# Two graph convolutions on transposed tiles with direct window gathers, and node rows regrouped to 2 KB runs

**Trace summary.** The page is one execution under the profiler, slowest core; times in us unless marked ns, Lnnn a source line. Parts: engine busy times, 40 slices in busy tenths (PEclk is TensorE's granted clock), DMA queues, the critical chain, the costliest instruction groups (busy, mean ns, idle before and its releaser), DMA issues. The chain is left out here.

```text
span 5859.2 us, 90989 instructions
## 1 busy us (share of the span) xinstructions
PE 4529.5 (77%) x21932; PEld 3279.1 (56%) x21932; DVE 3309.6 (56%) x10756; ACT 2218.4 (38%) x5226; POOL 2678.2 (46%) x2931
## 2 busy tenths in 40 slices
PE   2888858888629894998999998999799844444776
PEld 2666646667415552655444446777688833333665
DVE  4444426666602227999455553333366679996666
ACT  0222214444201112333555554555322246664444
POOL 2553026510037761222222226555477766664776
PEclk9889978898857776999999998999899955555667
DMA  2666437765392225555444444555588856664555
GB/s 55 173 173 155 116 110 212 217 174 153 110 124 57 57 50 168 166 163 152 128 145 144 145 131 144 161 163 162 149 263 262 263 153 173 174 175 120 157 158 150
DMA packets 1326295, 894.15 MB, mean 153 GB/s; under 512 B 175268, under 2 KB 1246024, under 8 KB 1325699
## 3 DMA queue, kind: packets, MB, share of 16 engines
q1 hardware_dynamic: 1132564, 632.09, 39.2%
q0 software_dynamic: 88848, 206.30, 12.9%
q10 hardware_dynamic: 104544, 51.92, 3.2%
HBM read 591.33 MB, written 311.29 MB: 154 GB/s over the span
## 5 line engine op out<-in xcount | busy, mean ns | idle before, releaser
L1632 POOL DMA_INDIRECT ga_win<-scratch_big,c_idx x392 | 372.0, 949 | 245.7 <-issue 96.4
L1632 POOL DMA_INDIRECT gc_win<-scratch_big,c_idx x392 | 374.4, 955 | 202.2 <-issue 97.9
L1632 POOL DMA_INDIRECT gb_win<-scratch_big,c_idx x392 | 372.3, 950 | 125.2 <-issue 112.1
L1632 POOL DMA_INDIRECT po_win<-scratch_big,c_idx x392 | 371.7, 948 | 124.3 <-issue 113.4
L913 DVE SCALAR_TENSOR_TENSOR sage_acc<-sage_acc,c_keep,sage_pagg 128x520 f32<-128x520 f32 (+1 forms) x200 | 150.3, 751 | 416.4 <-PE sage_pagg L1056 383.0
L2067 PE MATMUL ga_prow<-c_wg,ga_h1T 128*128 128x256 f32 x1568 | 354.6, 379 | 1.8 <-ACT ga_outb L2108 1.7
L2981 POOL TENSOR_TENSOR ff_small<-ff_small,ff_half_pow 128x4 f32<-128x4 f32 x98 | 98.7, 1007 | 540.2 <-DVE ff_small L2949 540.2
L2067 PEld LDWEIGHTS ga_prow<-c_wg,ga_h1T 128*128 128x128 f32 x1568 | 297.8, 190 | 84.3 <-issue 48.8
L1056 PE MATMUL sage_pagg<-sage_win,sage_onehot 128*128 128x130 f32 (+1 forms) x1600 | 249.8, 306 | 120.8 <-DMA sage_win<-scratch_msg 63.2
L1809 POOL TENSOR_TENSOR at_sumT<-at_outT,at_xT 128x512 f32<-128x512 f32 x98 | 125.5, 1280 | 460.4 <-ACT at_outT L1879 460.4
L1056 PEld LDWEIGHTS sage_pagg<-sage_win,sage_onehot 128*128 128x128 f32 x1600 | 231.4, 222 | 127.4 <-issue 70.8
(11 more groups left out here) (538 smaller groups left out, 12592.6 us busy)
## 6 DMA issues: line engine op xcount, KB each, us to landing
sage_tile<-in_x SPq DMA_DIRECT2D x204, 256.0 KB, 3.5
scratch_big<-ga_outb SPq DMA_DIRECT2D x98, 512.0 KB, 3.5
gb_rin<-scratch_big SPq DMA_DIRECT2D x98, 512.0 KB, 4.8
at_win<-scratch_msga SPq DMA_DIRECT2D x392, 68.5 KB, 1.9
sage_win<-scratch_msgx SPq DMA_DIRECT2D x408, 65.5 KB
sage_win<-scratch_msg SPq DMA_DIRECT2D x408, 64.0 KB
sage_tile<-scratch_h SPq DMA_DIRECT2D x102, 256.0 KB, 3.3
scratch_h<-sage_outb ACTq DMA_DIRECT2D x99, 256.0 KB, 2.4
```

Source lines behind the costliest of these rows:

```text
L1632: pool.indirect_dma_start(out=win[:, k, b, :], out_offset=None, in_=table, in_offset=bass.IndirectOffsetOnAxis(ap=idx[:, at:at + 1], axis= ...
```

**Starting point.**

| | us |
|---|---|
| time, median of 3 | 5867.99 (5862.74 to 5874.48) |
| the profiled execution's own time | 5860.85 |
| its span | 5859.2 |
| TensorE busy | 4529.5 (77%) |
| VectorE busy | 3309.6 (56%) |
| ScalarE busy | 2218.4 (38%) |
| GpSimd busy | 2678.2 (46%) |
| mean granted TensorE clock | 0.841 |

**Computes.**

```python
def sage_conv(x, src, dst, W_l, b_l, W_r, n_nodes):
    msg = x[src]
    agg = segment_sum(msg, dst)
    mean = agg / maximum(cnt, 1.0)[:, None]
    return mean @ W_l.T + b_l + x @ W_r.T
...
h = relu(sage_conv(x, ...W1...)); out = sage_conv(h, ...W2...)
x = layernorm(x + out)
...
h = relu(bn(conv(x, W0, b0)))         # gcn: A_norm (x W) + b, self loops in A_norm
h = relu(bn(conv(h, W1, b1)))
x = layernorm(x + log_softmax(conv(h, Wl, bl)))
x = layernorm(x + relu(segment_mean(x[src], dst) @ W + b))
```

**Change tried.** Both SAGE stages are rewritten in the manner of the pooling stage: windows are gathered from a copy of the rows in DRAM straight into SBUF, the sums come out transposed, and the node features are loaded transposed (x transposed by the host, h written both transposed and in rows). The window phase moves ahead of them, and the metadata loads of each tile, which the edge stage made, are now made in SAGE 1. The copy of x into the gather table is started at the beginning of the program. All node rows in DRAM are ordered so that the four rows which a partition holds of a tile lie together, and the gather's indices are turned to that order. The window phase writes its metadata in longer runs. The second GCN stage writes a second, scaled copy of its rows, and the third adds it by a product with the identity in PSUM instead of by VectorE. The removed conv_phase is left out below.

```diff
-def rows_at(dram, node):
-
-    return dram[ds(node, TILE), :].rearrange("(b p) f -> p b f", p=P)
-
-
 def rows_tile(dram, t):
-    return rows_at(dram, t * TILE)
+
+    return dram[t * TILE:(t + 1) * TILE, :].rearrange("(p b) f -> p b f", b=NB)
+
+
+def row_of_node(V, link, row, node, part):
+
+    link(V.tensor_scalar(row, node, 9, 9, ALU.logical_shift_right, ALU.logical_shift_left))
+    link(V.tensor_scalar(part, node, 127, 2, ALU.bitwise_and, ALU.logical_shift_left))
+    link(V.tensor_tensor(row, row, part, ALU.add))
+    link(V.tensor_scalar(part, node, 7, 3, ALU.logical_shift_right, ALU.bitwise_and))
+    link(V.tensor_tensor(row, row, part, ALU.add))
...
+            half = NODES // 2
+            act.dma_start(C.big[0:B1, :], A.x[0:B1, :]).then_inc(C.copied, 16)
+            for n in range(2):
+                act.dma_start(C.big[B1 + n * half:B1 + (n + 1) * half, :], A.x[n * half:(n + 1) * half, :]).then_inc(C.copied, 16)
...
-            sp.dma_start(C.emeta[EROWS:EROWS + OV * P, :].rearrange("(o p) c -> p o c", p=P), ov_rows[:, :, :]).then_inc(stored, 16)
+            sp.wait_ge(ov_ready, 4)
+            for h, (o, n) in enumerate(((0, P), (P, OV - P))):
+                sp.dma_start(C.emeta[EROWS + o * P:EROWS + (o + n) * P, :].rearrange("(o p) c -> o (p c)", p=P),
+                             ov_rows[0:n, h, :, :].rearrange("o p c -> o (p c)")).then_inc(stored, 16)
             sp.wait_ge(rows_ready, 4)
-            sp.dma_start(C.emeta[0:EDGES, :].rearrange("(p j) c -> p j c", j=EB), rows[:, :, :]).then_inc(stored, 16)
-            sp.wait_ge(stored, 48)
+            sp.dma_start(C.emeta[0:EDGES, :].rearrange("(p j) c -> p (j c)", j=EB), rows[:, :, :].rearrange("p j c -> p (j c)"))\
+                .then_inc(stored, 16)
...
+def load_windows(nc, C, eng, t, arrived):
+
+    starts = nc.values_load_multi_w_load_instructions(
+        C.ptr[0:1, NB * t:NB * (t + 1)], engines=(eng.engine,), min_val=0, max_val=EROWS + P * (OV - 1))[1]
+    for b in range(NB):
+        eng.dma_start(C.wmeta[:, NB * t + b, :], C.emeta[ds(starts[b], P), :]).then_inc(arrived, 16)
...
+def sage1_phase(nc, C, A):
+
+    NT = TILES
...
+            def nodes(t):
+                if t >= XR:
+                    sp.wait_ge(hid_ps, t - XR + 1)
+                sp.dma_start(xT[:, t % XR, :], A.xT[:, t * TILE:(t + 1) * TILE]).then_inc(x_in[t % XR], 16)
+
+            def store_features(t):
+                sp.wait_ge(hT_ready, t + 1)
+                sp.dma_start(C.sT[:, t * TILE:(t + 1) * TILE], hT[:, t % HR, :]).then_inc(hT_out[t % HR], 16)
+
+            def store_rows(t):
+                sp.wait_ge(row_ready, t + 1)
+                sp.dma_start(rows_tile(C.h, t), hrow[:, t % RR, :, :]).then_inc(row_out[t % RR], 16)
...
+            pool.wait_ge(C.copied, 16 * C.n_copies)
+            over.pool(pool)
+            for t in range(NT):
+                k = t % WR
+                if t == PARTS[part_of[t]][0]:
+                    pool.wait_ge(idx_made, part_of[t] + 1)
+                if t >= WR:
+                    pool.wait_ge(agg_done, t - WR + 1)
+                for b in range(NB):
+                    at = NB * t + b
                     pool.indirect_dma_start(
-                        out=gbuf[:, q, j, 0:F], out_offset=None, in_=gather_from,
-                        in_offset=bass.IndirectOffsetOnAxis(ap=idx[:, q, j:j + 1], axis=0)).then_inc(gathered[q], 16)
-                if q == 1:
-                    store_rows(i, 0)
-                elif not first:
-                    store_rows(i - 1, 1)
-
-            batch(0, 0)
-            batch(0, 1)
-            with pool.Fori(1, BATCHES // 2) as i:
-                batch(i, 0)
-                batch(i, 1)
-            store_rows(BATCHES // 2 - 1, 1)
-            pool.wait_ge(rows_in[0], 16 * (BATCHES // 2))
-            pool.wait_ge(rows_in[1], 16 * (BATCHES // 2))
-
+                        out=win[:, k, b, :], out_offset=None, in_=C.big[0:B2, :],
+                        in_offset=bass.IndirectOffsetOnAxis(ap=C.idx[:, 0, at:at + 1], axis=0)).then_inc(gathered[k], 16)
...
+            def sums(t):
+                q, k = t % 2, t % WR
+                pe.wait_ge(oh_ready, t + 1)
+                pe.wait_ge(gathered[k], 16 * NB * (t // WR + 1))
+                if t >= 2:
+                    pe.wait_ge(aT_ready, t - 1)
+                for b in range(NB):
+                    mm = T.matmul(pagg[q][:, b * P:(b + 1) * P], win[:, k, b, :], oh[:, t % OHR, b, :], start=True, stop=True)
+                mm.then_inc(agg_done, 1)
+
+            def hidden(t):
+                q = t % 2
+                pe.wait_ge(x_in[t % XR], 16 * (t // XR + 1))
+                if t >= 2:
+                    pe.wait_ge(hT_ready, t - 1)
+                T.matmul(pH[q][:, :], C.w1r[:, :], xT[:, t % XR, :], start=True, stop=False)
+                pe.wait_ge(aT_ready, t + 1)
+                T.matmul(pH[q][:, :], C.w1l[:, :], aT[:, q, :], start=False, stop=True).then_inc(hid_ps, 1)
+
+            def turn(t):
+                q = t % 2
+                pe.wait_ge(hT_ready, t + 1)
+                if t >= 2:
+                    pe.wait_ge(row_ready, t - 1)
+                for b in range(NB):
+                    mm = T.transpose(pR[q][:, b, :], hT[:, t % HR, b * P:(b + 1) * P], C.ident[:, :])
+                mm.then_inc(row_ps, 1)
...
+                S.activation(aT[:, q, :], pagg[q][:, :], ACT.Copy).then_inc(aT_ready, 1)
...
+                S.activation(hT[:, k, :], pH[t % 2][:, :], ACT.Relu, bias=C.b1l[:, :]).then_inc(hT_ready, 1)
...
+                V.tensor_copy(hrow[:, k, :, :], pR[t % 2][:, :, :]).then_inc(row_ready, 1)
...
+def sage2_phase(nc, C, A):
+
+    NT = TILES
...
+                T.matmul(pZ[q][:, :], C.w2r[:, :], hT[:, t % HR, :], start=True, stop=False)
+                T.matmul(pZ[q][:, :], C.w2l[:, :], aT[:, q, :], start=False, stop=True).then_inc(sum_ps, 1)
...
+                V.scalar_tensor_tensor(zT[:, q, :], pZ[q][:, :], C.b2l[:, :], xT[:, t % XR, :], ALU.add, ALU.add)\
+                    .then_inc(zT_ready, 1)
...
-            sp.dma_start(C.big[0:B1, :], A.x[0:B1, :]).then_inc(filled, 16)
...
-                for i in range(2 * NB):
-                    sp.dma_start(C.wmeta[:, at + i, :], C.emeta[ds(starts[i], P), :]).then_inc(win_in, 16)
...
+                sp.wait_ge(self_ready, t + 1)
+                sp.dma_start(rows_tile(C.zs, t), selfb[:, t % OR, :, :]).then_inc(self_in[t % OR], 16)
...
+                dve.wait_ge(out_ready, t + 1)
+                if t >= OR:
+                    dve.wait_ge(self_in[k], 16 * (t // OR))
+                V.tensor_tensor(selfb[:, k, :, :], outb[:, k, :, :], over_rows, ALU.mult).then_inc(self_ready, 1)
...
+                T.matmul(pu[t % UR][:, :, :], C.ones3[:, :], C.bias3[:, at:at + TILE], start=True, stop=False)
+                T.matmul(pu[t % UR][:, :, :], C.ident[:, :], zin[:, t % XR, :, :], start=False, stop=False)
+                for b in range(NB):
+                    mm = T.matmul(pu[t % UR][:, b, :], oh[:, q, b, :], win[:, k, b, :], start=False, stop=(b == NB - 1))
...
-                for b in range(NB):
-                    ins = V.scalar_tensor_tensor(u[:, k, b, :], zin[:, n, b, :], C.dinv[:, NB * t + b:NB * t + b + 1],
-                                                 pu[t % 3][:, b, :], ALU.mult, ALU.add)
-                ins.then_inc(u_ready, 1)
...
-            lambda: conv_phase(nc, C, "sage1", A.x, C.msgx, (A.x,), C.h),
-            lambda: conv_phase(nc, C, "sage2", C.h, C.msg, (C.h, A.x), C.x1),
             lambda: window_phase(nc, C, A),
+            lambda: sage1_phase(nc, C, A),
+            lambda: sage2_phase(nc, C, A),
...
+    a["xT"] = a["x"].T
+    a["x"] = a["x"].reshape(TILES, NB, P, D).transpose(0, 2, 1, 3).reshape(NODES, D)
...
```

More of the change, by code:

```diff
@@ new lines, in sage1_phase @@
+        aT = sb("aT", [P, 2, TILE])
+        hT = sb("hT", [P, HR, TILE])
+        hrow = sb("hrow", [P, RR, NB, D])
+        back = sb("back", [P, NB * 8], I32)
+        pagg = [ps("pagg_" + "ab"[q], [P, TILE]) for q in range(2)]
+        pH = [ps("phid_" + "ab"[q], [P, TILE]) for q in range(2)]
+        pR = [ps("prow_" + "ab"[q], [P, NB, D]) for q in range(2)]
+        pover = ps("pover", [P, D])
+        gathered = C.gathered["sage1"]
+        meta_in = [sem(f"meta_in{n}") for n in range(len(PARTS))]
@@ new lines, in _ @@
+            over.sync(sp)
+            for t in range(2, 2 + AHEAD, 2):
+                load_windows(nc, C, sp, t, meta_in[part_of[t]])
+            for t in range(2, NT + 5):
+                if t + AHEAD < NT:
+                    load_windows(nc, C, sp, t + AHEAD, meta_in[part_of[t + AHEAD]])
+                if t < NT:
+                    nodes(t)
+                if 4 <= t < NT + 4:
+                    store_features(t - 4)
+                if t >= 5:
+                    store_rows(t - 5)
@@ new lines, in _ @@
+        @block.tensor
+        def _(pe):
+            T = nc.tensor
```

(252 more changed lines are left out.)

863 lines of the change are left out of this document (117 added, 746 removed).

**Estimate beforehand.** It took the old SAGE stages as bound by stages following one another, the new ones by GpSimd's gather issue. Sum: 5868 - 370 - 45 - 25 + 10 - 100 - 20, about 5318 us, 8 in 10 between 5200 and 5450.

**Effect.** The edit saved 8.3% of the run time.

The changed kernel takes 5380.12 us (5375.61 to 5387.6), the old one beside it 5868.28 us: a ratio of 0.9169, 95% interval 0.9153 to 0.9185, or 488 us less. The forecast was 5318 us.

A forecast was written before the change was run, and what follows sets the result against it.

The forecast's parts named there:

- SAGE times: Both SAGE convolutions: GpSimd's issue of 392 gathers, 491 us, bounds each; 545 and 520 us, so 1435 us become 1065, gain 370.
- The failing step: Start of the kernel: three copies of x, about 135 us, end about when the window phase does; 10 us loss allowed.
- the shorter setup: Setup at the kernel's start: it gets shorter, a gain of 25 us.
- Window phase: Window phase, 110 us: two stores landing after 51.2 and 50.2 us cost a few as contiguous runs, gain 45 us.
- Third GCN stage: Third GCN convolution: VectorE loses 4 additions per tile, 135 us, then meets the gathers' 491 us: 525 us, gain 100.
- Runs of 2 KB: Other stages: longer runs relieve transfers, but TensorE, VectorE or GpSimd bind there, so a gain of only 20 us.
- The slower rival: Both SAGE convolutions: descriptor traffic starves them to 15 us per tile, 1470 us per pass, kernel about 6,250 us; slower 0.02.

**Why the prediction was right in direction and range, and 62 us too low.**

**Main cause: the rewritten SAGE stages.** They take 1083 us instead of 1480, 397 of the 488 us. The other parts of the change are small beside that. With the old row order the kernel took 5381.2 us, 1 more; with the old second and third GCN stages 5471.9 us, 92 more; the window phase got 45 us shorter, and the setup lost time. The old SAGE stages were not put back by themselves; their 397 us are read from the two traces. In the old stages TensorE had 1147 us of work and each tile passed several engines; the new ones have 721 us of it and no second trip of the messages through DRAM. What each of these two parts is worth by itself was not measured. The forecast counted about 16 products per tile against more than twenty; it was 16 against 36 (3140 and 7152 over two passes of 98 tiles), with four of the 16 at 512 columns and not at 128. It also had the old TensorE wait on VectorE and ScalarE in every step. In the old SAGE 1 it waited for ScalarE (122.8 us), but in the old SAGE 2 for loads: 77.6 us for node tiles and 63.2 us for windows.

**SAGE times: sizes right, one mechanism wrong.** The forecast put 545 and 520 us by GpSimd's issue of gathers; 540 and 528 us came. For SAGE 2 the reason holds: with a quarter of its gathers left out it lost 101 us. For SAGE 1 it does not: the same omission took 7 us off, no more than the spread between executions. There SyncE's own queue sets the pace, with about 5.3 us per tile for four metadata loads, their addresses, one node load and two stores. With half of the metadata loads on ScalarE's queue the whole kernel took 5342.8 us, 37 less, and with the omission on top SAGE 1 ended 146 us earlier than with the omission alone. The forecast had added something for the metadata loads, so its 545 us came near, but by luck: they do not add to the gathers' time, they set a limit of their own through the queue that issues them. The forecast also took the old stages from 123 us on, when the first windows were read; their gathers began at 84 us, so the gain is 397 and not 370.

**The failing step: the copies of x were put at 10 us.** The forecast let the shorter setup give 25 us and the copies, running beside it, cost 10. The setup came out 65 us longer, 80 us off the sum. The shorter setup was real: without the copies it ends at 47.6 us, where the old one ended at 84. The size of the copies was about right (they are through at about 123 us, against a forecast of 135, which reckoned with 3.1 times 12416 KB where it is 3.0), but not what waits behind them: loads of at most 256 KB took about 20 us each to issue while the copies ran, and VectorE idled for 101 us for the last of the setup's loads. So the rest of the setup and the whole window phase ran after the copies and not beside them. With the copies left out the kernel took 5289.8 us, 90 less, and SAGE 1 began at 121 us instead of 222. With 27 us more from the SAGE stages than forecast and some 12 us less from the other stages, that makes up about the 62 us of the miss.

The packets in the trace of the changed kernel show where the 20 us come from. Over 100 us in the midst of the copies SyncE's queue started 627 packets, none above 512 bytes, and the copies' queue 626, of which 594 had 49,664 or 57,344 bytes and took 2.6 us each (median). The packets of the two queues thus went one for one, and a weight load of 64 KB, which is 128 packets of 512 bytes, eight for each of 16 engines, waits for eight of the large ones: 21 us, an estimate from these numbers. Five such loads, issued from 1.2 to 3.5 us, landed at 27.9, 47.5, 72.8, 95.8 and 119.2 us, and what was issued behind them only after 120 us. The Trainium skill, DMA: Bandwidth & Descriptors, section Queues, rings and completion order, says that each transfer engine serves the queues which have work for it in turn, a packet at a time. The trace agrees, with 627 packets to 626. Why SyncE's issue is held back to the same pace is not shown.

**Window phase: right.** Two stores that landed after 51.2 and 50.2 us as short runs became contiguous ones, SyncE's issue of the second fell from 44.59 to 0.36 us, and the phase went from 103 to 58 us; 45 us were forecast.

**Third GCN stage: right, with a small bill left out.** Four additions per tile left VectorE, whose busy time fell from 570 to 455 us, and the stage got 99 us shorter where 100 were forecast, meeting the gathers' issue (392 gathers over 490 us of the 524.5). The forecast took 344 ns for each addition, 135 us in all; but their records overlap, and 100 of them held VectorE for 28.2 us, 110 us for all 392. The gathers being the limit, this changed nothing. The second store and the extra VectorE operation made the second GCN stage 8 us longer, which the sum lacked; undoing both stages cost 92 us.

**Runs of 2 KB: forecast 20 us, measured 1, within the spread of the runs.** The old order had 1,036,505 packets on the hardware queue and the new one 434,393, yet their time fell only from 41.7% to 38.9% of 16 engines: 0.417 x 16 x 5379.2 us over the packets is 35 ns each, and 0.389 x 16 x 5376.3 us is 77 ns. With the old order no stage got longer beyond the spread between executions, not even the second GCN stage at a share of 0.96. The Trainium skill, DMA: Bandwidth & Descriptors, section Specifications, puts the least transfer for line rate at 512 bytes. The trace agrees nearly: the old runs are that size, and a byte in them cost 7% more time (41.7 to 38.9).

**The edge stage** lost 16 us, which the forecast had only in its 20 us for all other stages; three things left that stage at once (the metadata loads, the conversion at its end and the copy of 12416 KB). With the copy alone back in it, in the kernel without the early copies, it took 600.4 us instead of 594.6; the other 10 us were not taken apart.

**The slower rival** did not come: descriptor traffic was to hold each SAGE tile to 15 us, and a tile takes about 5.3. Its 6,250 us also counted one such pass; with both it would have been 5318 - 1065 + 2 x 1470 = 7193 us.

**What to carry to other kernels.**

A large copy started early is not free because the engines are idle: ask which small loads share the transfer engines with it, how many packets they have to the copy's, and what waits for the last of them. When a stage is rewritten, count the issues of each queue per tile as one counts the engines' work; four tiny loads with computed addresses can set the pace although their bytes are nothing. A gain in packets is no gain in time until a row shows an engine that waits on those packets.

**What the runs showed of the hardware.**

The issue of a load by SyncE, 0.43 us when alone, took about 20 us while copies of 38 MB ran from another queue. Packets of the two queues started one for one (627 to 626 in 100 us), with 2.6 us for one of the copies' packets of 49,664 or 57,344 bytes. A packet of the hardware queue took 77 ns on average with rows merged to 2 KB against 35 ns with 512-byte rows, over the same 664.58 MB, so merging four rows saved 7% of the queue's time. Four metadata loads with computed addresses cost SyncE 1.90 us and a gap of about 1.9 us ahead of them. Indirect gathers of 128 rows issued back to back took 0.95 us each with 0.3 us between.
